# Six products of a projection in one step, 32 latents for tiles 0 to 15, and the latent unit's turned probabilities copied by VectorE

## The chip, the core and the metric

The kernel runs on one core of a Trainium2 chip. Its five engines have their own instruction queues and meet through semaphores: TensorE (PE: matrix products and transposes into the eight banks of PSUM), VectorE (DVE), ScalarE (ACT), GpSimd (POOL) and SyncE (SP, which issues transfers). The metric is the device time of one execution in microseconds, the median of several runs.

## What is computed

One block of a transformer with 4096 tokens of 256 channels: a layer norm, an attention of two kinds that are mixed by gates, and a mixture of eight experts. What matters here, cut from the reference:

```python
xn = _layernorm(x, axis=-1)
x = x + attn(xn, ...) + ffn(xn, ...)
# attn: 16 heads of 16 channels in windows of 64 tokens, and 8 latent heads
...
local = _local_window_attn(Q, K, V)
GQ = (x @ wgq).reshape(Bx, Sx, LATENT_HEADS, LAT_HD).transpose(0, 2, 1, 3)
GK = _pool_to_latents(x @ wgk)...    # 64 latents, each the mean of 64 tokens
GV = _pool_to_latents(x @ wgv)...
lsc = jnp.einsum('bhsd,bhnd->bhsn', GQ, GK) / np.sqrt(LAT_HD).astype(np.float32)
lmask = jnp.arange(N_LATENTS)[None, :] <= (jnp.arange(Sx) // chunk)[:, None]
lp = jax.nn.softmax(jnp.where(lmask[None, None], lsc, -jnp.inf), axis=-1)
rem = jnp.einsum('bhsn,bhnd->bhsd', lp, GV) ... @ r_out_w
out = gl * local + gr * rem
return out ... @ w_out
```

A token of tile t (128 tokens) sees latents 0 to 2t or 2t+1 alone, so that tiles 0 to 15 see 32 latents at most.

## The kernel before, in words

The program has three parts in time. A prologue normalizes x, turns it and makes the first projections (to 72.7 us). The attention follows, written out as steps (to about 501 us). Then come the experts: seven routed ones, and the one that every token takes.

**Units and steps.** The attention has 32 tiles of 128 tokens. A tile has five units in the order 0, latent, 1, 2, 3 (`unit`): four plain units of four heads each, and the latent unit of eight heads by 64 latents (512 columns). `steps` runs k from 0 to 165; step k starts unit k, and 20 steps (four tiles) are a super, of which there are eight. Latent units stand at k%5 = 1. Each engine has a function `step` that is written out for every k, so the order on each queue is fixed by the code.

**PE in step k** (L577 to L678): the scores of unit k (L600; the latent unit's mask and scores L591, L593) into banks 0 to 3, as soon as `s_rd` says that VectorE has read the scores of unit k-1; the four transposes of unit k-3 into bank 4 (L611), as soon as `p_sc` says that POOL has scaled them and `pt_a` that bank 4 was copied out; a tail product of an older tile (L622 at k%5 = 2, L627 at 3, L633 at 4); a piece of the next super's projection into bank 5; and the products of unit k-4 with the values (L677, latent L663).

**The projection.** Super s+1 has nine pieces, p = 0 to 8 (`PIECES`). A piece is six products: three for each half of the 256 channels (L526, hi by hi, hi by lo, lo by hi). The first half stands in step 2+2p of the super, the second in step 3+2p. Pieces 0 to 4 are 512 columns wide (keys, queries, latent queries), pieces 5 to 8 are 288 (values and gates). Ahead of the first half PE waits until bank 5 was emptied of piece p-1: by ACT for p-1 in `PA` (`proj_a`: L967, L970, L973, L974), else by VectorE (`proj_d`: L754, L757). The last super has no projection beside it.

**VectorE in step k:** tail work (L868 at k%5 = 0, L873 at 4, L877 at 3), the masked row minimum of unit k's scores, which also copies them out of PSUM (L896, four times; latent: maximum L890 and difference L892), the factors of unit k-1 (L916, L918; latent: L912, L914), and pieces 0, 1 and 3 of the projection. Before the scores it waits for `p_exp` of unit k-2, as it writes into one of two buffers.

**ACT in step k:** the copy of unit k-3's turned probabilities from bank 4 (L987), tail copies (L994, L1000), the exponentials of unit k (L1012, latent L1006), and its pieces of the projection. **POOL:** the scaling of unit k-1's probabilities (L422), the lower parts of the next super's x (L406), for k from 12 to 43 one scatter of rows (L433), and in the last super the first expert's weights (L456 to L469).

Lines that the change moves, as they stand before: `PIECES = {2 + 2 * p + k: (p, k) for p in range(9) for k in range(KD)}`, and on ACT `A.copy(pt1[n % 2], bank[4][:]).then_inc(m["pt_a"], 1)`.

## Time and profile before

| what | value |
|---|---|
| three runs | 1144.68 us median (1139.03 to 1146.05) |
| the profiled execution | 1145.64 us, its span 1143.9 us |
| PE busy | 1073.4 us (94% of the span) |
| VectorE busy | 610.2 us (53%) |
| ACT busy | 556.3 us (49%) |
| POOL busy | 446.0 us (39%) |
| prologue; attention; experts | 72.7 us; 72.7 to 501.4; 501.4 to 1143.9 |
| PE's granted clock over the span | 0.976 of 2.4 GHz |

The profile divides time by engine, and each row of its views names a line of the kernel, an engine, what is written and read, how often, how long, and for how long the engine sat idle ahead of it and who ended that. Shares over the whole span mix the three parts; the attention is read by supers and steps, and a step is taken from the start of one unit's scores on PE to the start of the next.

### The profile page before, as it was taken

What the parts mean: (1) busy time and instruction counts of PE and PEld (TensorE: products, weight loads), DVE (VectorE), ACT (ScalarE), POOL (GpSimd) and SP (SyncE); (2) the same over time, 40 slices, a digit from 0 to 9 for tenths busy, and PEclk for the clock granted to TensorE, in tenths of its full rate; (3) what the DMA queues carried; (4) which work ended last, traced back from release to release, by engine and by line L of the source; (5) the groups of instructions that cost most, each with busy time, mean ns of one, the idle gap of its engine ahead of it and who ended that gap; (6) DMA issues with size and microseconds to landing.
All of it is one profiled execution on the core that took longest, in us unless ns stands there. A gap on an engine that the chain in (4) does not pass through costs nothing. (4 is left out here: it accounts for less than half of the span.)

```text
span 1143.9 us, 28077 instructions
## 1 busy us (share of the span) xinstructions
PE 1073.4 (94%) x9732; PEld 870.6 (76%) x9733; DVE 610.2 (53%) x2174; ACT 556.3 (49%) x1751; POOL 446.0 (39%) x382
## 2 busy tenths in 40 slices
PE   4977999999999999879999999999998999999998
PEld 4955666666666665458888888888887888888887
DVE  6657777676777767823333333333342445444444
ACT  2445978888888988732222222222232323332322
POOL 8022788444544545937064342715511110011110
PEclk9988999999999999879999999999998999999999
DMA  8453334000010103132230403133001111111110
GB/s 264 159 185 111 102 110 122 14 24 16 16 30 2 30 9 106 38 137 76 93 135 30 138 28 138 54 111 138 28 19 46 56 34 40 37 55 55 55 37 19
DMA packets 53613, 82.78 MB, mean 72 GB/s; under 512 B 6032, under 2 KB 43024, under 8 KB 53264
## 3 DMA queue, kind: packets, MB, share of 16 engines
q1 hardware_dynamic: 39696, 43.80, 12.4%
q0 software_dynamic: 9600, 33.56, 8.5%
q10 hardware_dynamic: 4224, 4.19, 1.1%
q8 instruction: 56, 0.92, 0.3%
q14 instruction: 37, 0.30, 0.1%
HBM read 48.51 MB, written 26.74 MB: 66 GB/s over the span
## 5 line engine op out<-in xcount | busy, mean ns | idle before, releaser
L1168 PE MATMUL bank<-weights,fxh 128*128 x608 | 168.1, 399 | 1.3 <-DVE fxl L1220 1.2
L1324 PE MATMUL bank<-exh,weights 128*128 128x512 f32 x512 | 160.1, 394 | 2.8 <-PEq L1056 2.8
L896 DVE CUSTOM_DVE_ANT_0 wraw<-bank,mask 128x128 f32<-128x128 f32 x512 | 118.6, 287 | 43.5 <-PE bank L600 21.6
L1168 PEld LDWEIGHTS bank<-weights,fxh 128*128 128x128 f32 x608 | 112.5, 190 | 23.4 <-issue 1.9
L1306 POOL DMA_INDIRECT gat<-yg_rows,slot x32 | 30.4, 950 | 245.6 <-DVE acc L1386 204.3
L1225 DVE TENSOR_TENSOR hs<-sl,bank 128x512 f32<-128x512 f32 x76 | 52.2, 687 | 137.1 <-ACT sl L1092 137.0
L987 ACT COPY xts<-bank 128x512 f32<-128x512 f32 x160 | 93.5, 584 | 53.4 <-PE bank L611 51.4
L422 POOL TENSOR_TENSOR prob<-prob,fs 128x512 f32<-128x512 f32 x80 | 83.5, 1044 | 86.8 <-DVE fs L918 75.3
L422 POOL TENSOR_TENSOR wraw<-wraw,fs 128x512 f32<-128x512 f32 x80 | 83.4, 1043 | 87.1 <-DVE fs L918 73.4
L1092 ACT ACTIVATE sl<-bank 128x512 f32<-128x512 f32 x76 | 45.5, 599 | 146.8 <-PE bank L1168 146.8
L1187 PE MATMUL bank<-weights,hth 128*128 x608 | 113.6, 288 | 2.2 <-DVE htl L1232 2.2
L1324 PEld LDWEIGHTS bank<-exh,weights 128*128 128x128 f32 x512 | 97.0, 191 | 22.9 <-issue 3.0
L1358 ACT ACTIVATE esl<-bank 128x512 f32<-128x512 f32 x64 | 38.3, 598 | 135.6 <-PE bank L1324 135.6
L1012 ACT ACTIVATE wraw<-wraw,mx 128x128 f32<-128x128 f32 x256 | 99.9, 399 | 6.5 <-DVE mx L896 6.5
L1012 ACT ACTIVATE prob<-wraw,mx 128x128 f32<-128x128 f32 x256 | 99.8, 397 | 2.5 <-DVE mx L896 2.4
L1324 PE MATMUL bank<-exl,weights 128*128 128x512 f32 x256 | 100.6, 393 | 0.0
L1097 ACT CAST hth<-bank 128x512 fp32r<-128x512 f32 x76 | 40.9, 591 | 114.8 <-PE bank L1176 114.8
L1187 PEld LDWEIGHTS bank<-weights,hth 128*128 128x128 f32 x608 | 94.1, 191 | 2.5 <-issue 2.4
L1168 PE MATMUL bank<-weights,fxl 128*128 x304 | 94.7, 393 | 0.0
L1339 PE MATMUL bank<-weights,ehh 128*128 128x256 f32 x512 | 92.4, 283 | 0.0
L1187 PE MATMUL bank<-weights,htl 128*128 x304 | 85.9, 282 | 0.0
L1339 PEld LDWEIGHTS bank<-weights,ehh 128*128 128x128 f32 x512 | 80.4, 192 | 0.6
(221 smaller groups left out, 2355.8 us busy)
## 6 DMA issues: line engine op xcount, KB each, us to landing
st<-in_w_t POOLq DMA_DIRECT2D x21, 1024.0 KB, 8.4
vs<-v SPq DMA_DIRECT2D x64, 96.0 KB, 2.2
xg_rows<-zrow SPq DMA_DIRECT2D x1, 4864.0 KB, 18.3
xin<-xg_rows SPq DMA_DIRECT2D x38, 128.0 KB, 2.1
yg_rows<-ysb SPq DMA_DIRECT2D x38, 128.0 KB, 1.7
acc<-in_x SPq DMA_DIRECT2D x8, 512.0 KB, 5.0
xn_rows<-xn_t ACTq DMA_DIRECT2D x8, 512.0 KB, 3.5
xn_cols<-xnt SPq DMA_DIRECT2D x1, 4096.0 KB, 11.9
```

Source lines behind the costliest of these rows:

```text
L422: G.tensor_tensor(pv_, pv_, f_.rearrange("p (h o) -> p h o", o=1).broadcast_to([P, h_, n_]), ALU.mult).then_inc(m["p_sc"], 1)
L896: ins = V.tensor_tensor_reduce(sub[k % 2][:, c, :], bank[c][:, 0:P], mask[:, 0 if t == 0 else 1, :], -HD ** -0.5, 3.0e38, ALU.add, ALU.min ...
L987: A.copy(pt1[n % 2], bank[4][:]).then_inc(m["pt_a"], 1)
L1012: ins = A.activation(prob[k % 4][:, c, :], sub[k % 2][:, c, :], ACT.Exp, scale=-1.0, bias=mx[k % 2][:, c:c + 1], accum_out=sm[k % 4][:, c: ...
L1092: A.activation(sl[:, q, :], bank[2 * q][:], ACT.Silu).then_inc(m["silu"], 1)
L1097: A.copy(hth[:, 512 * q:512 * q + 512], bank[4 + q][:]).then_inc(m["hh"], 1)
L1168: last_ = T.matmul(bank[2 * q + ab][:], st_[:, k, :], wt[:, bass.ds(par, 1), k, ab, 512 * q:512 * q + 512].rearrange("p o f -> p (o f)"), ...
L1187: last_ = T.matmul(bank[6][:, 0:D], st_[:, P * c:P * c + P], wt[:, bass.ds(par, 1), c, :].rearrange("p o n -> p (o n)"), start=(n == 0), s ...
L1225: V.tensor_tensor(hs[:, 512 * q:512 * q + 512], sl[:, q, :], bank[2 * q + 1][:], ALU.mult).then_inc(m["h_sb"], 1)
L1324: last_ = T.matmul(bank[2 * (c % 2) + ab][:], wt[:, B0, k, ab, P * c:P * c + P], xs[:, k, :], start=(n == 0), stop=(n == 3 * KD - 1))
L1339: last_ = T.matmul(bank[4 + t][:, 0:D], hs_[:, c, P * t:P * t + P], wt[:, B0, c, :], start=(c == 0 and i_ == 0), stop=(c == FT - 1 and i_ ...
L1358: A.activation(esl[c % 2][:], bank[2 * (c % 2)][:], ACT.Silu).then_inc(m["e_silu"], 1)
```

## The change

Three edits stand in it.

1. **Projection.** All six products of piece p now stand in step 3+2p, and step 2+2p has none. The wait for bank 5, and for piece 0 the waits for x's lower parts, move to step 3+2p with them.
2. **Latents.** For tiles 0 to 15 the latent unit has 32 latents (`NH`), so 256 columns instead of 512: in the scores, the maximum, the difference, the exponential, the sum, the scaling, in two transposes instead of four, and in two products of 64 columns with the values (`gvh`) instead of four of 32 (`gvp`). The prologue makes `pool4`, `gvh` and `qrow` for it: four scalings on VectorE, two products on PE, four masked copies on VectorE, three small operations on POOL.
3. **The copy.** The latent unit's turned probabilities are copied out of bank 4 by VectorE (`pt_d`), in step k = n+3 behind the scores of unit k and ahead of the factors of unit k-1. ACT copies the plain units only (`plain` counts them), and PE waits for the one or the other (`turned_copy`).

The diff, cut to its core:

```diff
@@ -158,6 +158,11 @@
+            NH = NL // 2
+            pool4 = sa("pool4", [P, KD, 4, NH])
+            gvh = sa("gvh", [P, 2, 4 * HD])
+            qrow = sa("qrow", [P, 4])
+            seen = lambda t: NH if 2 * t + 2 <= NH else NL
...
@@ -208,6 +213,17 @@
+
+            def plain(k):
+
+                return k - (k + UN - 2) // UN
+
+            def turned_copy(eng, n):
+
+                if unit(n)[1] < 0:
+                    eng.wait_ge(m["pt_d"], unit(n)[0] + 1)
+                else:
+                    eng.wait_ge(m["pt_a"], plain(n) + 1)
...
@@ -553,6 +574,9 @@
+                            for k in range(KD):
+                                last_ = T.matmul(bank[7][:, 384:384 + P], pool4[:, k, :, :].rearrange("p a n -> p (a n)"),
+                                                 wraw[:, k, 3 * D + 2 * P:3 * D + 3 * P], start=(k == 0), stop=(k == KD - 1))
...
@@ -587,10 +611,12 @@
                             if u < 0:
-                                lat = lmask[:, NL - 2 - 2 * t:][:, 0:NL]
-                                T.matmul(bank[0][:].rearrange("p (h n) -> p h n", h=GH), ident_b[:],
-                                         lat.rearrange("p (o n) -> p o n", o=1).broadcast_to([P, GH, NL]), start=True, stop=False)
-                                T.matmul(bank[0][:], gqt[:, b, P * i:P * i + P], gkbd[:].rearrange("p h n -> p (h n)"),
+                                nl = seen(t)
+                                lat = lmask[:, NL - 2 - 2 * t:][:, 0:nl]
+                                dst = bank[0][:, 0:GH * nl].rearrange("p (h n) -> p h n", h=GH)
+                                T.matmul(dst, ident_b[:],
+                                         lat.rearrange("p (o n) -> p o n", o=1).broadcast_to([P, GH, nl]), start=True, stop=False)
+                                T.matmul(dst, gqt[:, b, P * i:P * i + P], gkbd[:, :, 0:nl],
                                          start=False, stop=True).then_inc(m["s_ps"], 1)
...
@@ -605,9 +631,9 @@
-                                pe.wait_ge(m["pt_a"], n)
+                                turned_copy(pe, n - 1)
...
-                            for c in range(4):
+                            for c in range(4 if unit(n)[1] >= 0 else GH * seen(unit(n)[0]) // P):
...
@@ -634,34 +660,38 @@
                         ps, p, part = piece(k)
-                        if p is not None:
-                            if p == 0:
-                                pe.wait_ge(m["x_lo"], 2 * ps + part + 1)
-                            if part == 0:
-                                s1, p1_ = (ps, p - 1) if p else (ps - 1, NPC - 1)
-                                if p1_ in PA:
-                                    pe.wait_ge(m["proj_a"], at(it, 2 * len(PA), len(PA) * s1 + pa_before(p1_) + 1))
-                                else:
-                                    pe.wait_ge(m["proj_d"], at(it, 2 * (NPC - len(PA)), (NPC - len(PA)) * s1 + pd_before(p1_) + 1))
-                            last_ = project(p, bank[5], (part,))
-                            if part == KD - 1:
-                                last_.then_inc(m["proj_ps"], 1)
-                            elif p == NPC - 1:
-                                last_.then_inc(m["half"], 1)
+                        if p is not None and part == KD - 1:
+                            s1, p1_ = (ps, p - 1) if p else (ps - 1, NPC - 1)
+                            if p1_ in PA:
+                                pe.wait_ge(m["proj_a"], len(PA) * s1 + pa_before(p1_) + 1)
+                            else:
+                                pe.wait_ge(m["proj_d"], (NPC - len(PA)) * s1 + pd_before(p1_) + 1)
+                            for part in range(KD):
+                                if p == 0:
+                                    pe.wait_ge(m["x_lo"], 2 * ps + part + 1)
+                                last_ = project(p, bank[5], (part,))
+                                if part == 0 and p == NPC - 1:
+                                    last_.then_inc(m["half"], 1)
+                            last_.then_inc(m["proj_ps"], 1)

...
                             i = t % (2 * SUP)
-                            pe.wait_ge(m["pt_a"], n + 1)
+                            turned_copy(pe, n)
                             if u < 0:
...
                                     pe.wait_ge(m["rt_rd"], 1)
-                                for c in range(4):
-                                    last_ = T.matmul(bank[7][32 * c:32 * c + 32, 0:P], gvp[:, c, :], pt1[n % 2][:, P * c:P * c + P],
-                                                     start=True, stop=True)
+                                if seen(t) == NL:
+                                    for c in range(4):
+                                        last_ = T.matmul(bank[7][32 * c:32 * c + 32, 0:P], gvp[:, c, :], pt1[n % 2][:, P * c:P * c + P],
+                                                         start=True, stop=True)
+                                else:
+                                    for c in range(2):
+                                        last_ = T.matmul(bank[7][64 * c:64 * c + 64, 0:P], gvh[:, c, :], pt1[n % 2][:, P * c:P * c + P],
+                                                         start=True, stop=True)
                             else:
...
@@ -743,6 +773,9 @@
+                    for a_ in range(4):
+                        ins = V.tensor_scalar(pool4[:, :, a_, :], pool_t[:, :, 0, 0:NH], NL / S, None, ALU.mult)
+                    ch.link(ins)
...
@@ -785,6 +818,9 @@
+                    for a_ in range(4):
+                        ins = V.tensor_scalar(gvh[:, :, HD * a_:HD * a_ + HD], bank[7][:, 384:384 + P].rearrange("p (c a d) -> p c a d", a=4, d=HD)[:, :, a_, :],
+                                              qrow[:, a_:a_ + 1], None, ALU.mult)
...
@@ -886,17 +922,26 @@
                             if u < 0:
-                                src = bank[0][:].rearrange("p (h n) -> p h n", h=GH)
+                                nl = seen(t)
+                                src = bank[0][:, 0:GH * nl].rearrange("p (h n) -> p h n", h=GH)
                                 V.tensor_reduce(lmx8[:], src, AX.X, ALU.max).then_inc(m["mx_done"], 1)
                                 v.wait_ge(m["mx_done"], t + 1)
-                                V.tensor_tensor(sub[k % 2].rearrange("p a b -> p (a b)").rearrange("p (h n) -> p h n", h=GH), src,
-                                                lmx8[:].rearrange("p (h o) -> p h o", o=1).broadcast_to([P, GH, NL]), ALU.subtract).then_inc(m["s_rd"], 2)
+                                V.tensor_tensor(sub[k % 2].rearrange("p a b -> p (a b)")[:, 0:GH * nl].rearrange("p (h n) -> p h n", h=GH), src,
+                                                lmx8[:].rearrange("p (h o) -> p h o", o=1).broadcast_to([P, GH, nl]), ALU.subtract).then_inc(m["s_rd"], 2)
                             else:
...
                                         ins.then_inc(m["s_rd"], 1)
+
+                        n = k - LT
+                        if 0 <= n < NT * UN and unit(n)[1] < 0:
+                            if n > 1:
+                                v.wait_ge(m["pv"], n - 1)
+                            v.wait_ge(m["pt_ps"], n + 1)
+                            nc_ = GH * seen(unit(n)[0])
+                            V.tensor_copy(pt1[n % 2][:, 0:nc_], bank[4][:, 0:nc_]).then_inc(m["pt_d"], 1)

...
@@ -981,10 +1026,11 @@
                         n = k - LT
-                        if 0 <= n < NT * UN:
+                        if 0 <= n < NT * UN and unit(n)[1] >= 0:
                             await_(a, m["pv"], it, 2 * NU, n - 1)
                             a.wait_ge(m["pt_ps"], at(it, 2 * NU, n + 1))
-                            A.copy(pt1[n % 2], bank[4][:]).then_inc(m["pt_a"], 1)
+                            nc_ = GH * seen(unit(n)[0]) if unit(n)[1] < 0 else 4 * P
+                            A.copy(pt1[n % 2][:, 0:nc_], bank[4][:, 0:nc_]).then_inc(m["pt_a"], 1)
```

On PE, around the latent unit of tile 5 (super 1, the steps of k = 25 and 26 before): scores, transposes, products of the projection (`wh`, `xh` and their lower parts), and the products with the values (`gvp`, `xts`).

```order
L600 MATMUL bank<-kt,qt 64x128 x8
L611 MATMUL bank<-ident,prob 128x128 x4
L526 MATMUL bank<-xh,wh 128x512
L526 MATMUL bank<-xl,wh 128x512
L526 MATMUL bank<-xh,wl 128x512
L663 MATMUL bank<-xts,gvp 32x128 x4
L591 MATMUL bank<-lmask,ident_b 128x512
L593 MATMUL bank<-gkbd,gqt 128x512
L611 MATMUL bank<-ident,wraw 128x128 x4
L526 MATMUL bank<-xh,wh 128x512
L526 MATMUL bank<-xl,wh 128x512
L526 MATMUL bank<-xh,wl 128x512
```

The same two steps on PE after the change:

```order
L626 MATMUL bank<-kt,qt 64x128 x8
L637 MATMUL bank<-ident,prob 128x128 x4
L547 MATMUL bank<-xh,wh 128x512
L547 MATMUL bank<-xl,wh 128x512
L547 MATMUL bank<-xh,wl 128x512
L547 MATMUL bank<-xh,wh 128x512
L547 MATMUL bank<-xl,wh 128x512
L547 MATMUL bank<-xh,wl 128x512
L693 MATMUL bank<-xts,gvh 64x128 x2
L617 MATMUL bank<-lmask,ident_b 128x256
L619 MATMUL bank<-gkbd,gqt 128x256
L637 MATMUL bank<-ident,wraw 128x128 x4
```

Step 25 now has all six products of piece 1, three of which stood in step 24; the three of piece 2 have left the latent unit's step for the step behind it, and the latent unit's own products are half as wide.

On VectorE, at the end of step k = 29 and the start of step 30 before (the last of four reads of the scores, the factors, piece 3 of the projection `qt`, the tail `acc`, the first read of the next scores):

```order
L896 ISA wraw,mx1<-bank3,mask 128x128
L896 ISA mx1 128x1
L916 TENSOR_TENSOR fs0<-sm0,gsg 128x4
L918 RECIPROCAL fs0<-fs0 128x4
L757 TENSOR_SCALAR qt<-bank5,qmask 128x512 x2
L868 TENSOR_TENSOR acc<-bank7,acc 128x256
L896 ISA wraw,mx0<-bank0,mask 128x128
```

The same place on VectorE after the change:

```order
L933 ISA wraw,mx1<-bank3,mask 128x128
L933 ISA mx1 128x1
L944 COPY xts0<-bank4 128x256
L961 TENSOR_TENSOR fs0<-sm0,gsg 128x4
L963 RECIPROCAL fs0<-fs0 128x4
L790 TENSOR_SCALAR qt<-bank5,qmask 128x512 x2
L904 TENSOR_TENSOR acc<-bank7,acc 128x256
L933 ISA wraw,mx0<-bank0,mask 128x128
```

The copy of the turned probabilities stands in front of the factors of unit k-1.

## Rows read from the trace of the kernel before

**Rows 1.** Stretches: length; busy PE, PEld, DVE, ACT, POOL (instructions); clock; DMA share; GB/s.

```profile
72.70:135.00 62.30, 50.44 (x650) 32.98 (x650) 48.75 (x235) 40.93 (x162) 29.88 (x31) 0.86 0.42 131
135.00:186.60 51.60, 47.89 (x736) 32.27 (x728) 38.03 (x194) 44.07 (x174) 43.91 (x44) 1.00 0.40 121
288.60:338.80 50.20, 47.39 (x726) 32.22 (x722) 35.80 (x194) 43.84 (x174) 23.44 (x24) 1.00 0.07 18
439.30:467.60 28.30, 23.71 (x413) 14.59 (x407) 21.87 (x120) 24.22 (x99) 20.79 (x20) 1.00 0.27 93
467.60:477.80 10.20, 8.79 (x113) 5.31 (x111) 8.87 (x24) 6.65 (x28) 9.64 (x7) 0.50 0.33 104
```

**Rows 2.** Waits of PE, supers 1 to 6 (135 to 439.3): total us, times, longest.

```profile
PE bank L526 <- ACT qt L967: 4.3, 6, 0.7
PE bank L526 <- ACT gsg L974: 3.1, 12, 0.5
```

**Rows 3.** Timeline of PE in super 4, a plain and a latent step with products.

```profile
300.86 0.47 PE L600 MATMUL bank<-kt,qt 32*64 32x128 f32 x16
301.26 0.66 PE L611 MATMUL bank<-ident,prob 128*128 128x128 f32 x4
301.68 0.48 PE L526 MATMUL bank<-xh,wh 128*128 128x512 f32 x1
...
302.55 0.43 PE L663 MATMUL bank<-xts,gvp 128*32 128x128 f32 x8
302.91 0.39 PE L591 MATMUL bank<-lmask,ident_b 128*128 128x512 bf16 x1
...
304.00 0.60 PE L611 MATMUL bank<-ident,wraw 128*128 128x128 f32 x4
...
305.81 0.48 PE L600 MATMUL bank<-kt,qt 32*64 32x128 f32 x16
```

**Rows 4.** Timeline of PE in the prologue, first product of two six-product pieces.

```profile
62.70 0.48 PE L526 MATMUL bank<-xh,wh 128*128 128x512 f32 x1
...
64.18 0.40 PE L526 MATMUL bank<-xh,wh 128*128 128x512 f32 x1
```

**Rows 5.** Timeline of PE in the last super, starts of steps without products.

```profile
449.91 0.47 PE L600 MATMUL bank<-kt,qt 32*64 32x128 f32 x16
...
451.59 0.39 PE L591 MATMUL bank<-lmask,ident_b 128*128 128x512 bf16 x1 [0.27 <-DVE mx L896]
...
454.49 0.48 PE L600 MATMUL bank<-kt,qt 32*64 32x128 f32 x16 [0.85 <-DVE wraw L892]
...
456.28 0.47 PE L600 MATMUL bank<-kt,qt 32*64 32x128 f32 x16
...
458.13 0.48 PE L600 MATMUL bank<-kt,qt 32*64 32x128 f32 x16
...
460.51 0.47 PE L600 MATMUL bank<-kt,qt 32*64 32x128 f32 x16
```

**Rows 6.** Groups by line and shape in super 4: count, busy us, mean ns, idle.

```profile
L896 DVE CUSTOM_DVE_ANT_0 wraw<-bank,mask 128x128 f32<-128x128 f32 x64 | 14.9, 287 | 6.5 <-PE bank L600 3.3 <-ACT wraw L1006 0.9 <-ACT wraw L1012 0.9
L987 ACT COPY xts<-bank 128x512 f32<-128x512 f32 x20 | 11.7, 585 | 5.1 <-PE bank L611 4.9
L890 DVE TENSOR_REDUCE lmx<-bank 128x8 f32<-128x512 f32 x4 | 2.8, 691 | 3.4 <-PE bank L593 3.4
L754 DVE COPY kt<-bank 128x512 f32<-128x512 f32 x2 | 1.4, 676 | 0.1
```

**Rows 7.** Timeline of VectorE in super 4, first read of step 90's scores.

```profile
315.88 0.28 DVE L896 CUSTOM_DVE_ANT_0 wraw<-bank,mask 128x128 f32<-128x128 f32 x1
```

**Rows 8.** Timeline of POOL and VectorE in super 1, where the scatter runs.

```profile
147.23 1.05 POOL L422 TENSOR_TENSOR prob<-prob,fs 128x512 f32<-128x512 f32 x1
...
146.60 1.71 DVE L916 TENSOR_TENSOR fs<-sm,gsg 128x4 f32<-128x4 f32 x1
```

**Rows 9.** Timeline of VectorE in the prologue, its two operations of piece 3.

```profile
65.77 1.41 DVE L757 TENSOR_SCALAR qt<-bank,qmask 128x512 f32<-128x512 f32 x2 [1.72 <-PE bank L526]
```

More of the change, by code:

```diff
@@ L104, in moe_block @@
             pooled zero_out rt_exp rt_oh rt_pre rt_done gk_ps gk_done gmats wqt_ps wqt_sb wg_ps wg_sb x_hi x_lo half
-            proj_ps proj_a proj_d prev_k gate_e s_ps s_rd p_exp f_mul f_rdy p_sc rt_rd pt_ps pt_a pv
+            proj_ps proj_a proj_d prev_k gate_e s_ps s_rd p_exp f_mul f_rdy p_sc rt_rd pt_ps pt_a pt_d pv
             xr_a rem_ps cmb2 yt_ps yt_a mt_d o_ps o_d mx_done xt_out e_xh e_xl e_u e_silu e_h e_hh e_hl e_y
@@ L349, in _ @@
                     g.wait_ge(m["early"], 1)
+                    ch.link(G.memset(qrow[:], 1.0))
+                    ch.link(G.affine_select(out=qrow[:], in_=qrow[:], compare_op=ALU.is_ge, fill=0.0, base=0,
+                                            pattern=[[-NH, 4]], channel_multiplier=1))
+                    G.affine_select(out=qrow[:], in_=qrow[:], compare_op=ALU.is_ge, fill=0.0, base=NH - 1,
+                                    pattern=[[NH, 4]], channel_multiplier=-1)
                     G.memset(ones[:], 1.0)
@@ L417, in scale @@
                         if unit(k)[1] < 0:
-                            pv_, f_ = prob[k % 4].rearrange("p a b -> p (a b)").rearrange("p (h n) -> p h n", h=GH), fs[k % 4][:, 0:GH]
+                            pv_, f_ = prob[k % 4].rearrange("p a b -> p (a b)")[:, 0:GH * seen(unit(k)[0])].rearrange("p (h n) -> p h n", h=GH), fs[k % 4][:, 0:GH]
                         else:
@@ L911, in step @@
                             if u < 0:
-                                V.tensor_reduce(s4[:], prob[n % 4].rearrange("p a b -> p (a b)").rearrange("p (h n) -> p h n", h=GH), AX.X, ALU.add).then_inc(m["f_mul"], 1)
+                                V.tensor_reduce(s4[:], prob[n % 4].rearrange("p a b -> p (a b)")[:, 0:GH * seen(t)].rearrange("p (h n) -> p h n", h=GH), AX.X, ALU.add).then_inc(m["f_mul"], 1)
                                 v.wait_ge(m["f_mul"], n + 1)
@@ L1005, in step @@
                                 a.wait_ge(m["s_rd"], 2 * k + 2)
-                                ins = A.activation(prob[k % 4].rearrange("p a b -> p (a b)"), sub[k % 2].rearrange("p a b -> p (a b)"),
+                                ne = GH * seen(unit(k)[0])
+                                ins = A.activation(prob[k % 4].rearrange("p a b -> p (a b)")[:, 0:ne], sub[k % 2].rearrange("p a b -> p (a b)")[:, 0:ne],
                                                    ACT.Exp, scale=HD ** -0.5)
```

## The prediction

> **What bounds the kernel now.** I read the stretches first. The experts are PE from end to end and the change does not touch them, so everything happens in the attention, 428.7 us of the span. In supers 1 to 6 PE is busy for 47.4 to 47.9 of 50.2 to 51.6 us at the full 2.4 GHz, and ACT for about 44 [rows 1]. PE leads, but ACT is close behind, and POOL in super 1 too (43.9 of 51.6, with the scatter).
>
> The timeline of PE shows what one step is made of [rows 3]. A plain step with three products takes 2.05 us (300.86 to 302.91): scores and transposes 0.82, products 0.87, values 0.36. There PE waits for nothing. The latent step takes 2.90 (302.91 to 305.81). That is not PE's own work: in the last super, which has no products at all, the latent step also takes 2.90 (451.59 to 454.49), with 0.85 of idle time that VectorE ends [rows 5]. It is a chain: scores 1.09 on PE, then the maximum and the difference on VectorE, 0.69 each, then the next scores. **So the three products that stand in a latent step cost nothing today.** A plain step has such a floor as well: without products it takes 1.68 (449.91 to 451.59), of which PE idles 0.27. An empty step is therefore only 0.37 shorter than one with three products, though it has 0.87 less work.
>
> The waits of PE show what the first edit can remove: bank 5 not yet emptied by ACT, 4.3 + 3.1 us over six supers, 1.23 per super [rows 2].
>
> **The first edit, six products in one step.** Six products in a row take 1.48 (62.70 to 64.18) in the prologue [rows 4], 0.25 each, so three more in a step add 0.72, and 0.42 for the pieces that are 288 wide (by columns). A full plain step becomes about 2.75, the empty one beside it 1.68.
>
> Per super with 64 latents:
> - Two latent steps lose products that were free and stay at 2.90, while the next step grows: 0.72 + 0.42 = +1.14.
> - The third latent step gets six: 1.09 + 0.42 + 1.6 + 0.36, about 3.4 instead of 2.90. The step ahead of it loses three and does not get shorter, because VectorE takes piece 3 first, 1.41 long [rows 9], and starts reading the scores only behind it, with no idle time ahead of them [rows 7]: +0.5.
> - Six plain pairs: 4.10 becomes 4.43 at worst (+0.33). Where a tail product fills the empty step (1.79, 1.85, 2.38 in rows 5) PE is the bound again and the pair is about even. Between +2.0 and -0.3 together; I take +0.35, as most empty steps have a tail product.
> - The waits for bank 5 go, since ACT gets a whole empty step to empty it: -1.23.
>
> Sum +0.75 per super, bounds -0.8 and +2.4.
>
> **The second edit, 32 latents, supers 0 to 3.** The scores halve: -0.54. VectorE's price per column comes from 128 columns in 287 ns and 512 in 691 [rows 6]: 1.05 ns, so 256 fewer give -0.27 for the maximum and for the difference. The chain falls from 2.90 to 1.82. Per super: two empty latent steps -1.08 each; the first one of a super I count at -0.6, because VectorE still has the gates there and ACT's copies are late (it ends the super with two casts and a piece); the one with six products, bound by PE, -0.54. Two transposes fewer in four steps, at 0.42 for four (301.26 to 301.68) [rows 3]: -0.84. The sum over 256 columns, 0.27 shorter, lets the tail's mix start earlier: -0.4. Together -4.5.
>
> Two things no row shows. The products with 64 columns of values have half as many instructions and half the concurrency: between -0.2 and +0.36 (the whole group takes 0.36 today) per latent unit, I take 0. And the scores' moving operand is now read in runs of 32: at worst their half is lost again, +2.2 per super; I take 0.
>
> **The third edit, the copy.** On VectorE it costs 0.68 for 512 columns (676 ns, the copy of the keys out of PSUM) and 0.41 for 256; ACT saves 0.585 [rows 6]. It stands in step k%5 = 4, which lasts 2.38 without products. VectorE has read its scores there after some 1.6 to 1.9 (the floor of a plain step, and the tail's addition ahead of it), copies until 2.0 to 2.6, and the next scores start at 2.38. Behind the copy wait the factors of unit k-1 (for POOL), piece 3 and the tail's addition. POOL idles more than half of supers 3 to 6 (23.4 busy of 50.2), so the factors have time. I count nothing on the path but 0.3 in the last super, where the step behind is empty too. If the cover were gone it would be 16 x 0.41 + 16 x 0.68 = 17 us.
>
> One rule bears on it. In the trace the factors' TENSOR_TENSOR, four columns with both operands in SBUF, lasted 1.71 beside POOL's work and ended with POOL's scaling [rows 8], where 128 columns out of PSUM take 0.287; the copy of the keys out of PSUM shows no such stretch, 0.676 on the mean [rows 6]. The Trainium skill (SBUF — State Buffer, section "Who interferes with whom") has the same split: two SBUF inputs contend with GpSimd, at most one does not outside the two-port modes. By that rule the copy, which reads PSUM, keeps its 0.68.
>
> **Prologue.** Two products and eight small operations of VectorE ahead of piece 3, where it idles 1.72 [rows 9]: +0.2.
>
> **The sum.** Super 0: -4.0 (the same terms, but its first eight steps are VectorE's routing, 48.75 busy of 62.3). Super 1: -2.5, because POOL stays busy there for some 42 (43.9 less four halved scalings of 1.05 [rows 1, 8]) and each of its gaps now counts, as PE would need 47. Supers 2 and 3: -3.7 each. Supers 4 to 6: +2.25. Last super, where POOL's weights set the pace (9.64 busy of 10.2): +0.3. Prologue +0.2. Together -11.2 on the profiled 1145.64, so 1134.4. The median of the runs lies 1.0 below that execution: **1133.5**.
>
> **Rivals.**
> - *ACT and POOL eat half of it.* With some 47 us per super ACT would be busy for 40 to 41, and its copies of the turned probabilities stand behind the exponentials of a full step; a late copy stops the transposes. If ACT or POOL holds supers 0 to 3 at 48 to 49, the gain is 5 to 6: 1139. For it speaks the closeness of ACT, against it the copies and exponentials that it loses (4 x 0.585 + 4 x 0.27 per super).
> - *The regrouping is free.* If empty steps are filled by the tails and the better spread of ACT's work, supers 1 to 6 lose nothing, and six times 0.75 are saved, with a little in super 0: 1128.
> - *Slower: the clock falls.* In the last super, after waits, PE ran at 0.50 for 10.2 us [rows 1]; with all work at half pace that costs up to 5.1. The change makes thin stretches (steps 0 to 2 of a super have no product). Two such falls eat the gain, one in each of supers 1 to 6 costs 30: 1164. Against it: the first 28.3 us of the last super have no products at all and ran at 1.00 [rows 1]. The Trainium skill (TensorE: Matmul & The Clock Gate, section "A second HAM failure mode: psum-queue depth-cycling") warns of exactly this, short idle gaps between groups of matmuls that make the clock go back and forth. By that rule the thin steps would be the danger; the trace bears it out only in the second half of the last super.
>
> **How the numbers follow.** My sum (1129 to 1138) has 0.50, ACT and POOL 0.25, the free regrouping 0.18, the clock 0.07. The range 1124 to 1144 leaves out the clock's case, the best part of the free regrouping and a little of the rest. A measurement of this kernel tells about 1% from no change, here 1133.2: the forecast lies on that edge. Faster by over 1%: the free regrouping and just over half of my sum, 0.45; within 1%: 0.48; slower: 0.07.
>
> **What would show it.** Latent steps of tiles 0 to 15 near 1.85 on PE's timeline, 2.90 in tiles 16 on; full plain steps near 2.75, empty ones near 1.7; no wait for bank 5; supers 4 to 6 a little longer than 50.2, supers 2 and 3 near 47; VectorE's copy of 0.41 or 0.68 with nobody waiting for it; the clock at 1.00 in supers 1 to 6. The forecast is wrong if PE waits for ACT's copies or POOL's scaling in many steps, if the latent step stays well above 1.85, or if the clock falls.

## The result, and the profile after

The changed kernel takes 1131.59 us in the median (1129.05 to 1133.13), the kernel before, beside it on the same chip, 1142.27. The ratio is 0.9899, with a 95% interval of 0.9875 to 0.9924; a second time it was 0.9895 (0.9869 to 0.9922). The change makes the kernel 1.0% faster. I had said 1133.5.

The profiled execution took 1133.13 us and spans 1131.0, where that of the kernel before spans 1143.9. Its stretches: the prologue, then supers 0 to 5, then the last super (columns as in [rows 1]; each super runs from its first scores to the next super's, the last one to the start of its last scores).

```profile
0.00:73.90 73.90, 56.33 (x271) 53.53 (x272) 44.38 (x161) 25.35 (x54) 24.34 (x61) 1.00 0.55 192
73.90:130.98 57.08, 44.88 (x630) 30.92 (x630) 45.51 (x239) 38.20 (x160) 28.04 (x30) 0.88 0.46 142
130.98:179.40 48.42, 44.42 (x705) 31.39 (x698) 35.52 (x198) 40.88 (x170) 42.42 (x45) 1.00 0.40 126
179.40:227.74 48.34, 44.38 (x705) 31.37 (x699) 35.56 (x198) 40.86 (x170) 27.33 (x29) 1.00 0.18 51
227.74:274.98 47.24, 44.34 (x706) 31.37 (x699) 33.22 (x198) 40.90 (x170) 21.72 (x24) 1.00 0.08 19
274.98:325.97 50.99, 47.12 (x725) 32.36 (x719) 37.61 (x198) 42.15 (x170) 23.20 (x24) 1.00 0.08 18
325.97:376.71 50.74, 46.95 (x729) 32.33 (x723) 37.62 (x198) 42.15 (x170) 23.46 (x24) 1.00 0.08 18
...
427.44:474.45 47.01, 38.13 (x635) 23.33 (x630) 38.61 (x180) 35.25 (x143) 36.95 (x32) 0.93 0.24 79
```

With 32 latents a super now takes 47.2 to 48.4, with 64 it takes 50.7 to 51.0. The clock is 1.00 in supers 1 to 6, as before. Against the lengths of before (measured in the same way), with what I had forecast:

| stretch | before | after | difference | forecast |
|---|---|---|---|---|
| prologue | 72.67 | 73.90 | +1.2 | +0.2 |
| super 0 | 62.37 | 57.08 | -5.3 | -4.0 |
| super 1 | 51.53 | 48.42 | -3.1 | -2.5 |
| supers 2, 3 | 51.50, 50.51 | 48.34, 47.24 | -3.2, -3.3 | -3.7 each |
| supers 4 to 6 | 50.25, 50.24, 50.23 | 50.99, 50.74, 50.73 | +1.7 in sum | +2.25 in sum |
| last super | 46.28 | 47.01 | +0.7 | +0.3 |
| what is behind it | 658.3 | 656.6 | -1.8 | 0 |

The last row holds the end of the attention and the experts. The experts, which the change doesn't touch, take 642.5 and 642.3 (from 501.4 and 488.7 on). The end of the attention takes 15.9 and 14.3, at a granted clock of 0.69 and 0.88, and most of this row's -1.8 goes with that clock: the kernel with the first edit alone has 14.4 there at 0.88, the one with the third alone 15.8 at 0.69. In the twelve traces of this study the whole row lies between 651 and 658, and the experts alone between 636.8 and 642.5: PE is busy there for 626.0 us with its 3740 instructions at a granted clock of 1.00 (the kernel with the copy back on ACT), and for 631.7 us with the same number at 0.99 (the kernel before). So the experiments are compared by their ratios and by supers 1 to 6, where the clock is 1.00 in all traces and which repeat within some 0.1 us (47.24 and 47.23 for super 3 in two traces of the changed kernel). Super 0 doesn't repeat so well: it takes 57.01 and 55.87 in two kernels below that do the same there (grouping by pair, without and with the cast on POOL).

What PE waits for in supers 1 to 3 (total us, times, longest):

```profile
PE bank L626 <- DVE wraw L929: 3.1, 9, 0.5
PE bank L637 <- POOL wraw L443: 2.2, 2, 1.2
PE bank L693 <- DVE acc L904: 1.7, 3, 0.6
PE bank L617 <- DVE mx L933: 1.7, 6, 0.3
PE bank L637 <- ACT xts L1033: 1.1, 3, 0.4
```

The waits for bank 5 [rows 2] are gone: no line here names the projection. In their place stand VectorE's reading (scores that wait for the scores of the step ahead to be read) and a new one: the transposes wait for ACT's copy once in each super, for 0.2 to 0.4. The timeline of PE at the beginning of super 3 shows where, and what a latent step is now:

```profile
229.42 0.28 PE L617 MATMUL bank<-lmask,ident_b 128*128 128x256 bf16 x1 [0.25 <-DVE mx L933]
...
231.25 0.48 PE L626 MATMUL bank<-kt,qt 32*64 32x128 f32 x16 [0.32 <-DVE wraw L929]
232.16 0.63 PE L637 MATMUL bank<-ident,wraw 128*128 128x128 f32 x4 [0.42 <-ACT xts L1033]
```

The latent step is 229.42 to 231.25, 1.83 us, where the forecast chain was 1.82 and the step of before 2.90. The step behind it starts at 231.25 and its transposes come 0.42 late.

### The profile page after: what moved, and what is told of

Read it like the earlier page. It is cut to its first block and busy times, and to the rows that moved or that the text cites. A ratio compares the mean times of both kernels' runs of the same rounds, so it can differ in the third digit from the quotient of the medians.

```text
span 1131.0 us, 27904 instructions
## 1 busy us (share of the span) xinstructions
PE 1054.0 (93%) x9640; PEld 864.8 (76%) x9641; DVE 608.3 (54%) x2214; ACT 537.0 (47%) x1719; POOL 439.5 (39%) x385
## 5 line engine op out<-in xcount | busy, mean ns | idle before, releaser
L443 POOL TENSOR_TENSOR wraw<-wraw,fs 128x512 f32<-128x512 f32 (+1 forms) x80 | 80.0, 999 | 86.3 <-DVE fs L963 68.7
L443 POOL TENSOR_TENSOR prob<-prob,fs 128x512 f32<-128x512 f32 (+1 forms) x80 | 80.1, 1001 | 82.1 <-DVE fs L963 71.7
L1033 ACT COPY xts<-bank 128x512 f32<-128x512 f32 x128 | 74.7, 583 | 56.0 <-PE bank L637 54.5
L626 PE MATMUL bank<-kt,qt 32*64 32x128 f32 x2048 | 61.9, 298 | 20.5 <-DVE wraw L929 15.8
```

Of the source, the lines that this page charges most:

```text
L443: G.tensor_tensor(pv_, pv_, f_.rearrange("p (h o) -> p h o", o=1).broadcast_to([P, h_, n_]), ALU.mult).then_inc(m["p_sc"], 1)
L626: last_ = T.matmul(bank[j][W * w_:W * w_ + W, 0:P], qt[32 * j:32 * j + 32, b, o, g2, c0:c0 + W], kt[32 * j:32 * j + 32, b, g2, c0:c0 + P], ...
L1033: A.copy(pt1[n % 2][:, 0:nc_], bank[4][:, 0:nc_]).then_inc(m["pt_a"], 1)
```

## The experiments

Nine kernels, and the changed one once more. Each ratio is to the kernel before on the same chip; the lengths of supers are from the traces ("attention" is from the first scores to the start of the last unit's scores):

| kernel | ratio to before | super 1 | 2 | 3 | 5 | attention |
|---|---|---|---|---|---|---|
| before | 1 | 51.53 | 51.50 | 50.51 | 50.24 | 412.9 |
| changed | 0.9899 | 48.42 | 48.34 | 47.24 | 50.74 | 400.6 |
| first edit alone | 1.0002 | 51.77 | 51.73 | 50.79 | 50.71 | 414.7 |
| third edit alone | 0.9981 | 51.49 | 51.19 | 50.24 | 50.23 | 412.2 |
| second and third | 0.9878 | 49.10 | 48.79 | 47.84 | 50.22 | 401.0 |
| first and second | 0.9889 | 48.21 | 48.24 | 47.32 | 50.74 | 399.9 |
| mixed grouping | 0.9893 | 48.54 | 48.43 | 47.26 | 49.78 | 398.2 |
| grouping by pair | 0.9837 | 47.73 | 47.33 | 46.34 | 49.76 | 393.9 |
| four transposes | 0.9882 | 48.59 | 48.37 | 47.41 | 50.74 | 400.8 |
| cast on POOL | 0.9869 | 48.68 | 48.38 | 47.01 | 50.70 | 400.6 |
| by pair, and the cast | 0.9865 | 48.01 | 47.82 | 46.20 | 49.76 | 393.7 |

**The first edit alone.** The kernel before, with this in PE's step:

```diff
-                        if p is not None:
-                            ...
-                            last_ = project(p, bank[5], (part,))
+                        if p is not None and part == KD - 1:
+                            ...
+                            for part in range(KD):
+                                last_ = project(p, bank[5], (part,))
```

> The kernel before with the first edit alone: all six products of a piece stand in its second step; 64 latents everywhere, ACT copies all turned probabilities. My ledger: +0.75 us per super that has pieces (latent pairs +1.14, third latent step +0.5, six plain pairs +0.35, waits for bank 5 -1.23), seven such supers, so +4 to +6 us against the kernel before. Rival 'the regrouping is free': between -7 (the waits for bank 5 go and nothing comes in their place) and 0. On PE's timeline both expect no wait for bank 5; mine expects latent steps of 2.90 ahead of full steps that are 0.7 to 1.1 longer than before.

Measured: ratio 1.0002 (0.9991 to 1.0013). Super 3 and a super with 64 latents behind it:

```profile
238.16:288.95 50.79, 47.00 (x730) 32.34 (x723) 36.01 (x194) 43.62 (x174) 23.45 (x24) 1.00 0.08 18
288.95:339.69 50.74, 46.94 (x728) 32.35 (x723) 36.07 (x194) 43.75 (x174) 23.47 (x24) 1.00 0.08 18
```

Waits of PE in supers 3 to 6 of this kernel:

```profile
PE bank L611 <- DVE wraw L903: 10.2, 12, 0.9
PE bank L602 <- DVE mx L907: 2.4, 8, 0.3
PE bank L673 <- DVE acc L878: 2.3, 4, 0.6
```

The waits for bank 5 are gone, and the super is 0.5 longer all the same: VectorE's waits took their place. The sum of the terms held (+0.5 where I had +0.75), and so did the single ones, read from the starts of scores on PE's timeline in super 5 of both kernels: the latent pairs 6/7 and 16/17 cost 0.71 and 0.39 (1.10, forecast 1.14), the pair 10/11 costs 0.40 (forecast 0.5), the six plain pairs give 0.99 back (forecast +0.35 for the work and -1.23 for the waits, -0.88). Over the attention it is +1.8, less than a run of this kernel can tell, and less than the 4 to 6 that I expected: supers 1 to 3 lose only 0.25 each, and super 0 gains 0.3.

**The third edit alone.** VectorE copies, ACT no longer does; 64 latents, products in every step:

```diff
+                        if 0 <= n < NT * UN and unit(n)[1] < 0:
+                            ...
+                            V.tensor_copy(pt1[n % 2][:, 0:nc_], bank[4][:, 0:nc_]).then_inc(m["pt_d"], 1)
...
-                        if 0 <= n < NT * UN:
+                        if 0 <= n < NT * UN and unit(n)[1] >= 0:
```

> The kernel before with the third edit alone: VectorE copies the latent unit's 512 turned columns, ACT no longer does; 64 latents everywhere, three products per step. My ledger: 0, within +-1.5 us. Rival 'ACT's relief is worth something': ACT loses 0.585 in every fifth step, so its emptying of bank 5 comes earlier and up to half of the 1.23 us of waits per super goes: -3 to -4 us. Rival 'VectorE pays': 0.68 of the copy stands ahead of the factors, which POOL waits for; with no cover 32 x 0.68, so up to +20 us.

Measured: ratio 0.9981 (0.9967 to 0.9995), of which 0.7 us lies in the attention. Supers 2 and 3 are 0.3 shorter, the others don't move (super 5: 50.24 to 50.23). The relief of ACT is worth next to nothing, and the load on VectorE doesn't show.

**Without the first edit** (32 latents and the copy, products in every step as before).

> The changed kernel without its first edit: 32 latents for tiles 0 to 15 and VectorE's copy, but three products per step as before. My ledger, step by step from the traces of both kernels: supers 4 to 6 lose the 0.5 to 0.75 that the regrouping costs there; in supers 0 to 3 latent steps with three products take 2.2 (0.55 scores, 0.42 transposes, 0.87 products, 0.36 values) instead of 1.83, but the full steps beside them fall back from 2.6 to 3.2 to some 2.3: about -1 per super. Together 5 to 7 us faster than the changed kernel, so about 1125. Rival 'the two edits need each other' (with 32 latents the latent step has no idle time for its products to hide in, so the regrouping costs nothing there): 1129 to 1132, at most 2 us faster than the changed kernel.

Measured: ratio 0.9878 (0.9863 to 0.9893). Supers 4 to 6 are back at 50.2, without the 0.5 that the regrouping costs there, as my ledger had it. But supers 0 to 3 are 0.45 to 0.7 *longer* than in the changed kernel, where I expected them 1 shorter, so nothing remains: the rival was right. Super 3, and on PE's timeline the step that shows why:

```profile
229.42:277.27 47.85, 44.71 (x706) 31.30 (x699) 33.10 (x199) 40.93 (x171) 21.74 (x24) 1.00 0.08 19
```

```profile
233.90 0.63 PE L638 MATMUL bank<-ident,wraw 128*128 128x128 f32 x4 [0.48 <-ACT xts L1037]
...
269.24 0.40 PE L548 MATMUL bank<-wh,xh 128*128 128x288 f32 x1 [0.77 <-ACT gsg L1023]
```

The first row is step 2: its transposes wait for ACT's copy here as well, so that wait isn't the regrouping's. The second row is the latent step 16. I expected 2.2 for a latent step with products, and steps 6 and 11 take that (2.15); step 16 takes 2.88, because its first product waits 0.77 for ACT to empty bank 5. Before, the same product of super 4 waited only 0.25, in a step that VectorE's chain makes 2.90 long anyway; the shorter chain uncovers the wait:

```profile
330.62 0.40 PE L526 MATMUL bank<-wh,xh 128*128 128x288 f32 x1 [0.25 <-ACT gsg L974]
```

In super 3 of this kernel PE waits 1.9 us for ACT's emptying of bank 5, in super 4, with 64 latents, 1.2:

```profile
PE bank L548 <- ACT gsg L1023: 1.2, 3, 0.8
PE bank L548 <- ACT qt L1016: 0.7, 1, 0.7
```

So shorter latent steps make the single bank of the pieces scarcer, and only there does the regrouping pay: -0.6 in super 3. The pair of steps 16/17 turns most: grouping its piece costs 0.39 with 64 latents, and gives 0.66 with 32 (5.06 to 4.40). The Trainium skill (Perfetto Trace Analysis, section "Matmuls") wants independent groups of matmuls to rotate through different PSUM banks so that emptying one overlaps the next group; all nine pieces here share one bank, and these 1.9 us are what the trace shows of it. A second bank for the pieces wasn't tried, so that the one bank is the cause is argued from these waits and not shown.

**The copy back on ACT** (first and second edit, without the third).

> The changed kernel without its third edit: ACT copies the latent unit's turned probabilities too (256 columns for tiles 0 to 15, 512 after). My ledger gives the copy's place nothing: supers 1 to 6 within 0.2 us of the changed kernel each. Rival: ACT has no idle time where a super begins once the steps are short, so the relief counts in tiles 0 to 15: +0.3 to +0.8 in each of supers 0 to 3, none in supers 4 to 6.

Measured: 0.9889 (0.9858 to 0.9920), with the changed kernel at 0.9895 beside it. Super 3 takes 47.32 instead of 47.24, supers 1, 2 and 4 are 0.1 to 0.3 shorter. The third edit's place is worth nothing, in this company too. In single steps it moves time both ways: without it step 2 of super 3 is 0.16 longer (2.42), and step 12 0.25 shorter (1.79). In the changed kernel VectorE's copies in supers 1 to 6, by shape (count, busy us, mean ns, idle before):

```profile
L944 DVE COPY xts<-bank 128x512 f32<-128x512 f32 x12 | 8.2, 685 | 0.0
...
L944 DVE COPY xts<-bank 128x256 f32<-128x256 f32 x12 | 5.0, 419 | 0.0
```

Forecast 0.68 and 0.41. Only five of these 24 copies ran while POOL worked, all of 256 columns and in supers 1 and 2; two of them lay wholly inside a scaling (at 142.57 and 191.20), and each of the five took 0.42, as the others did. The rule on VectorE's and GpSimd's shared port that I had cited (the Trainium skill, SBUF — State Buffer, section "Who interferes with whom") lets an operation with at most one SBUF input, outside the two-port modes, run beside GpSimd without contention. Those five copies agree with it; no copy of 512 columns ran beside POOL, so for them the trace shows nothing.

**Four transposes.** The changed kernel, with the two transposes put back in tiles 1 to 15:

```diff
-                            for c in range(4 if unit(n)[1] >= 0 else GH * seen(unit(n)[0]) // P):
+                            for c in range(4 if unit(n)[1] >= 0 or n > 1 else GH * seen(unit(n)[0]) // P):
```

> The changed kernel, but PE turns all four blocks of a latent unit in tiles 1 to 15 (the upper two are old data that nobody reads; only two are copied and used). It tells what the two transposes fewer were worth. My prediction's term: 0.21 in each of steps 4, 9, 14 and 19, so supers 1 to 3 become 0.84 longer each, 3.3 us in all. Rival (steps 4, 9 and 19 end with VectorE's reading and not with PE): only step 14 grows, +0.2 per super, under 1 us in all.

Measured: 0.9882 (0.9856 to 0.9907); super 3 takes 47.41 instead of 47.24, all of it in step 14 (2.05 to 2.22). The rival was right, and its reason is nearly so: the three other steps are held by VectorE, though by another of its operations. Step 4 of super 3 in the changed kernel on PE, and on VectorE:

```profile
236.89 0.44 PE L637 MATMUL bank<-ident,prob 128*128 128x128 f32 x2
237.31 1.13 PE L659 MATMUL bank<-ow,mixt 128*128 128x256 f32 x4
```

```profile
236.23 0.69 DVE L787 COPY kt<-bank 128x512 f32<-128x512 f32 x1 [0.52 <-PE bank L547]
236.84 0.41 DVE L909 TENSOR_TENSOR mixt<-bank,remg 128x256 f32<-128x256 f32 x1
```

and the same step of PE with four transposes:

```profile
237.81 0.66 PE L637 MATMUL bank<-ident,prob 128*128 128x128 f32 x4
238.31 1.06 PE L659 MATMUL bank<-ow,mixt 128*128 128x256 f32 x4
```

Behind the transposes PE needs `mixt`, which VectorE finishes at 237.25. With two transposes or four, the product with `ow` starts 0.8 to 0.9 behind the step's first scores (236.49 and 237.41), and the step lasts 2.24: two transposes less were covered by another wait in the same step. In steps 9 and 19 the product starts 0.50 or 0.51 behind the first transpose, with two or four. In step 14 VectorE has `mixt` in time, and there two transposes less move it by the forecast 0.21, from 0.49 to 0.28 behind the first transpose (the changed kernel, then the one with four):

```profile
261.97 0.44 PE L637 MATMUL bank<-ident,wraw 128*128 128x128 f32 x2
262.25 1.07 PE L659 MATMUL bank<-ow,mixt 128*128 128x256 f32 x4
```

```profile
262.89 0.66 PE L637 MATMUL bank<-ident,wraw 128*128 128x128 f32 x4
263.38 1.03 PE L659 MATMUL bank<-ow,mixt 128*128 128x256 f32 x4
```

**The cast of a super on POOL.** To see whether the 0.42 in step 2 is ACT's full row, its second cast (0.60 us, just ahead of the late copy) was given to POOL:

```diff
-                            A.copy(xh[:, 1, :], xnt[:, 1, W + (s_ + 1) * SW:W + (s_ + 2) * SW]).then_inc(m["x_hi"], 1)
...
+                            G.tensor_copy(xh[:, 1, :], xnt[:, 1, W + (s_ + 1) * SW:W + (s_ + 2) * SW]).then_inc(m["x_hi"], 1)
```

> The changed kernel, but the second cast of a super (xh, 0.60 us, in step 0) stands on POOL, which idles 2.35 us there, instead of ACT. In tiles 0 to 15 PE waits 0.42 in step 2 for ACT's copy of the turned probabilities, which stands right behind that cast. Theory (ACT's row is full where a super begins, and the 0.42 is the price of that): step 2 falls from 2.25 to about 1.8 in supers 1 to 3, -0.4 each, -1.3 us in all; supers 4 to 6 unchanged. Rival (VectorE's reading or POOL's scaling holds step 2 anyway, or POOL's cast delays the scaling): step 2 or the one behind it stays or grows, and supers 1 to 3 are within 0.1 us of the changed kernel.

Measured: 0.9869 (0.9845 to 0.9893). PE in steps 2 and 3 of super 3:

```profile
231.29 0.48 PE L631 MATMUL bank<-kt,qt 32*64 32x128 f32 x16 [0.32 <-DVE wraw L934]
231.70 0.66 PE L642 MATMUL bank<-ident,wraw 128*128 128x128 f32 x4
...
233.77 0.66 PE L642 MATMUL bank<-ident,wraw 128*128 128x128 f32 x4 [0.22 <-POOL wraw L443]
```

The wait for ACT is gone and step 2 falls from 2.25 to 1.79: that was its cause. But now the transposes of step 3 wait 0.22 for POOL's scaling. Super 3 gains 0.2. In supers 1 and 2, where POOL has the scatter as well, step 2 falls to 1.79 too, but steps 1 and 3 grow: the wait for POOL's scaling is 1.5 instead of 1.0 in super 1 and 1.2 in super 2, and the two supers take 48.68 and 48.38, no shorter than the changed kernel's. The cast also went with the grouping by pair:

> The grouping by pair with the same cast on POOL. Theory: step 2 falls from 2.95 to about 2.5 in supers 1 to 3 (super 3 from 46.34 to about 45.9), supers 4 to 6 stay at 49.76: 1.3 us faster than the grouping by pair, 0.983 of the kernel before. Rival: super 3 stays at 46.3.

Measured: 0.9865 (0.9842 to 0.9889), super 3 at 46.20 instead of 46.34, and 393.7 for the attention instead of 393.9. Step 2 of super 3 fell to 2.80, where I expected 2.5. Nothing gained.

**Which pieces to group.** Pairs of steps that were shorter in super 5 of the changed kernel than before (8/9, 14/15, 18/19) keep their six products, the others are split:

```diff
+            WHOLE = (3, 6, 8)
...
+                        if p is not None and (part == KD - 1 or p not in WHOLE):
+                            parts = range(KD) if p in WHOLE else (part,)
```

> The changed kernel with the regrouping kept for three pieces only (pieces 3, 6 and 8, in steps 8/9, 14/15 and 18/19, where the pair of steps became shorter in supers 4 to 6: 6.17 to 5.42, 4.70 to 4.36, 5.07 to 4.80); the other six pieces are split over two steps as in the kernel before. My ledger: the pairs that became longer (0.17 + 0 + 0.7 + 0.4 + 0.18 + 0.39 per super) fall back: -1.8 in each of supers 4 to 6, about -1 in each of supers 0 to 3 (their latent steps with products return to 2.2): 8 to 10 us faster than the changed kernel, about 1122. Rival 'a pair's price hangs on its neighbours' (the waits for bank 5 come back, 4.3 + 3.1 us in six supers): no faster than the kernel with every piece split, about 1125 to 1131.

Measured: 0.9893 (0.9877 to 0.9908). Supers 1 to 3 are as long as in the changed kernel within 0.12, super 0 is 1.3 longer, supers with 64 latents take 49.76 to 49.78. That is 0.45 better than all split and 0.95 better than all grouped, but I expected 48.9: each theory has half of it. Pair 14/15 keeps its gain (4.36, split 4.69); pair 8/9 does not (6.10 instead of 5.42). PE in step 9:

```profile
299.07 0.63 PE L638 MATMUL bank<-ident,prob 128*128 128x128 f32 x4 [0.41 <-ACT xts L1037]
```

When piece 2 is split, step 7 is 0.70 shorter (2.49), but ACT is through with the copy that these transposes wait for, behind its two operations on piece 2 (1.24), 4.5 after step 7's transposes began, as in the changed kernel. The gain of 8/9 had been paid for in 6/7. The next kernel bears that out: in its super 3 piece 2 is whole, and pair 8/9 takes 5.41 (6.10 in super 3 of this one).

**Grouping by pair.** With 32 latents pieces 2, 3, 6, 7 and 8 whole, with 64 pieces 3, 6 and 8:

```diff
+            whole = lambda p, k: p in ((2, 3, 6, 7, 8) if seen(k // UN) < NL else (3, 6, 8))
```

> The changed kernel with the grouping chosen per stretch from the pairs of steps measured so far: in tiles 0 to 15 (32 latents) pieces 2, 3, 6, 7 and 8 are whole, in tiles 16 on (64 latents) pieces 3, 6 and 8; the other pieces are split over their two steps. If pairs (and their direct neighbours) add up: supers 1 to 3 lose 0.6 each against the changed kernel (pair 10/11: 5.23 to 4.6), so super 3 at about 46.6, supers 4 to 6 stay at 49.78 as in the mixed grouping: 5 us faster than the changed kernel in the attention. If a pair's price hangs on the whole row of steps: super 3 stays at 47.2 to 47.8 and the kernel is within 3 us of the changed one.

```profile
225.24:271.58 46.34, 44.35 (x705) 31.37 (x698) 32.90 (x198) 40.86 (x170) 21.75 (x24) 1.00 0.08 20
271.58:321.34 49.76, 47.28 (x726) 32.34 (x719) 37.56 (x198) 42.12 (x170) 23.23 (x24) 1.00 0.08 18
```

Measured: ratio 0.9837 (0.9806 to 0.9868), 6.7 us less attention than the changed kernel. Super 3 fell by 0.9 where I expected 0.6: pair 10/11 gave the expected 0.61, pair 12/13 another 0.27. In this comparison it beats both kernels. The whole time is less sure than the supers: five executions of this kernel lie between 1122.2 and 1127.8 us, at granted clocks of 0.987 to 0.979, and with the cast on POOL the same grouping has the ratio 0.9865 where the cast alone has 0.9869, though the traces show an attention 6.9 us shorter (393.7 and 400.6). The changed kernel beside it, once more:

> The changed kernel once more, as the one the next three are compared with on one chip: 0.986 to 0.992 of the kernel before.

It had 0.9895.

## Why the prediction came out, and where its steps didn't

The total was near (1131.59, said 1133.5), in part by luck: inside it two terms were wrong, with opposite signs, and of the 12.9 us between the two profiled executions 1.6 lie in the end of the attention, which ran at a lower clock before.

**The first edit, +0.75 per super.** Right for 64 latents, a little too high (+0.5), and its parts one by one as told above; only its lower bound of -0.8 doesn't follow from them (1.14 + 0.5 - 0.3 - 1.23 is +0.1). For 32 latents the step failed: I took the price of 64 latents over unchanged, though it was worked out from latent steps that VectorE holds at 2.90. With the second edit the latent steps with products become PE's and then ACT's, and the regrouping *gains* 0.45 to 0.7 in each of supers 0 to 3. Over the attention the first edit, added last, is worth 0.4 us. What an edit is worth depends on the order: in super 3 the first alone costs 0.28 (50.51 to 50.79), the second and third without it give 2.67 (to 47.84), and all together give 3.27 (to 47.24), 0.9 more than the two numbers add up to. In the forecast's order, the first edit and then the others, the two terms were +0.28 (said +0.75) and -3.55 (said -4.5). The rival "the regrouping is free" was right in the sum, though not by its reason: super by super it isn't free, the two halves cancel.

**The second edit, -4.5 per super.** It gave -3.55 in super 3 (50.79 with the first edit alone, 47.24 with all). The chain was right: the two empty latent steps fell by 1.07 each (forecast 1.08), the one with six products by 0.53 (0.54). The first latent step of a super fell by 1.07 too, but 0.46 of that came back in the step behind: -0.61, where I had -0.6 for just this reason, ACT's late copies. The earlier mix (steps 3 and 13) gave 0.31 of the 0.4. The term that failed is the **transposes: -0.84, measured -0.18**. I had read their 0.42 off a plain step without asking what PE needs next in the four steps in which they stand; in three of them it is `mixt`, which VectorE delivers about when four transposes are through, so that with two PE waits for it. The last 0.2 is one step, 12, that is some 0.25 longer in super 3 alone; with the copy back on ACT it is 1.79 again. VectorE begins to read its scores 1.05 behind their start, and 0.69 behind it with the copy on ACT; why stays open. Both unknowns came out at the value that I took: the latent step is at its chain's length, so the operand in runs of 32 costs nothing that shows, and steps 5, 10 and 15, in which the values' 64-column products stand, are as long as with the first edit alone (2.76, 2.39 and 2.16, there 2.75, 2.38 and 2.14).

**The third edit, 0.** Right in three comparisons: alone, taken out, and in the durations. In the last super it costs 0.45 in step 10 (2.32 instead of 1.88, forecast 0.3), and step 12 gives as much back.

**ACT and POOL.** Their rival didn't happen in its size, but its mechanism is there: 0.2 to 0.4 per super for ACT, and 1.0 and 1.2 for POOL in supers 1 and 2. I had counted 1.2 for POOL, in super 1 alone.

**Super 0** gained 5.3 instead of 4.0. With 32 latents and split products it gains 4.6; the regrouping adds 0.7, all of it in steps 10 to 19 (23.43 to 22.79), where I had counted it as a cost of 0.75. That turn alone is as large as the miss. But the first ten steps, with VectorE's routing, ran at granted clocks of 0.71 to 0.85 in the twelve traces and don't repeat (35.05 and 33.68 with the same program), so what each edit gave in them stays open.

**Prologue.** The two products cost 0.4 on PE, twice my 0.2. Another 0.8 comes from the second block of the input, which VectorE begins at 12.93 instead of 12.01, when the transfer has brought it; the traces of the other kernels have it anywhere from 12.2 to 13.2, those without the second edit too (12.3 and 12.8).

**The clock** stayed at 1.00 in supers 1 to 6 of the changed kernel, thin steps or not, and in those of the first edit alone. The rule on going back and forth in short gaps (the Trainium skill, TensorE: Matmul & The Clock Gate, section "A second HAM failure mode: psum-queue depth-cycling") is not borne out in any of these supers. In super 0 and in the last super the granted clock was 0.88 and 0.93, where it had been 0.86 and 0.89 before the change. The Trainium skill (Perfetto Trace Analysis, section "Matmul Optimizations") advises the opposite of thin steps, matmuls back to back in batches, because the engine scales its power with its use. In supers 1 to 6 that had nothing to give: six products in one step or three in two, the clock is 1.00.

## What to carry to other kernels

Price each step by what ends it, and after every edit ask the question anew: a saving on the leading engine counts only if nothing later in the same step is waited for, and the price of one edit can change its sign under the next. Work moved out of a step that another engine holds costs its full length elsewhere; moved out of a step that waits for a buffer, it pays. A table of step lengths by position, from one profile for each variant, finds such places faster than the total does, and choosing place by place made the attention here 6.7 to 7.1 us shorter than grouping everywhere or nowhere.

## What I had not expected

- A wait hides behind the engine's own last instruction: PE's row of step 4 shows no idle time, yet two transposes more moved the product behind them by only 0.08 (236.89 to 237.31, and 237.81 to 238.31), where step 14 shows 0.21. Only VectorE's row (`mixt` done at 237.25) tells it.
- Clearing ACT's place at the beginning of a super (0.46 of PE's time) turned up at once as a wait for POOL, 0.22 in super 3, where POOL is busy for only 22.3 of 47.0 us.
- The experts, untouched, differ by up to 5.7 us between traces with the granted clock (1.00 and 0.99 over some 640 us), and the end of the attention by another 1.8 (0.88 and 0.69): together over half of what the whole change gives.
